# A three-layer graph attention network on one core: the destinations of the edges by one load of 16-bit integers, and the products for them two groups ahead

## The chip, the cores and the metric

The kernel runs on one core of a Trainium2 chip. Its engines are TensorE (PE, matrix products), VectorE (DVE), ScalarE (ACT), GpSimd (POOL) and SyncE (SP), which here only issues DMAs. The metric is the device time of one execution in microseconds; what is compared is the median of several runs.

## What is computed

A graph of 6250 nodes and 206250 edges, sorted by destination, goes through three layers of GATv2 attention; then come a residual, a normalisation and a last layer with means of the edges' attributes. The heart of a layer is this (`src`, `dst` are the ends of the edges):

```python
xl = (x @ Wl + bl).reshape(n, heads, outc)
e_feat = jax.nn.leaky_relu(xl[src] + (x @ Wr + br).reshape(n, heads, outc)[dst], NEG_SLOPE)
logits = jnp.einsum('ehc,hc->eh', e_feat, att)
m = jax.ops.segment_max(logits, dst, num_segments=n)
a = jnp.exp(logits - m[dst])
denom = jax.ops.segment_sum(a, dst, num_segments=n)
a = a / denom[dst]
out = jax.ops.segment_sum(xl[src] * a[:, :, None], dst, num_segments=n)
```

## The kernel before, in words

**Stages and items.** After a part that makes the first layer's tables, there are three stages, one for each layer. A stage walks over 62 items. An item is a chunk of 3328 edges (26 tiles of 128 edges, in seven groups of four tiles, the last group of two) against a window of 128 nodes. The functions `pipeline` and `edge_step`/`pe_step`/`act_step` lay three items over each other: in one step an item *opens* (its logits are made), the item before it *closes* (maxima, softmax weights, sums), and the next one *begins*. In stages 0 and 1 a fourth, the window that was closed last, is *turned* into the next layer's tables.

**What an item needs, by engine.**
- GpSimd gathers the rows `xl[src]`, 26 indirect DMAs, one for each tile (L729), into one of two buffers of `xl_g`. The gathers of item k+2 go into the buffer of item k, so the first of them waits for `msg_done[0]` of item k: for VectorE's first message (L1329) of the step that closes k.
- ScalarE makes two one-hot matrices. `S` (edge by node, L947 and L950) serves the sums. `ST` (node by edge) serves the products: L970 makes |dst - node| out of a PSUM bank, L972 makes relu(1 - that). There is one `ST`, not two.
- For `ST` each partition needs the destinations of all edges of the chunk. They lie in HBM as two digits in bf16 (`digit_tab`, made at the start by L1143 to L1147 and written back). SP loads the 2 x 3328 digits (L565), and TensorE spreads a group of 512 to all 128 partitions by a product with `digit_w` (L782, `spread_group`) into one of two banks, `spread_ps`.
- TensorE's products `ST^T x xr_w` (L792, `expand(g)`) fetch the transform of each edge's destination, a group of four tiles at a time, into one of two pairs of banks, `zp`. VectorE adds the gathered rows (L1230, `z`), which waits for `expanded[g]`; then come L1237, L1246 and L1260, which end in the logits.
- For the item that closes: `close("rows")` turns the logits (L799); VectorE runs scans over them (L1287, L1288: `runs`; then `carries`, and L1311, L1313: `maxima`), TensorE turns the maxima (L802), ScalarE takes the exponential (L987), VectorE makes the messages (L1329) group by group, and TensorE adds them up by node (L820, `sums`, and in stage 0 L812, the sums of the edges' attributes, 26 products an item). After the last of them VectorE merges the window's state (L1338 to L1364), with a rescaling by ScalarE (L1000) in the middle; in stages 0 and 1 it then normalises the row (L1372 to L1388).

**What sets the order.** Each engine's order is written out by hand in its step function; engines meet only in semaphores. On TensorE: close("rows"), `expand(0)`, spread(2), `expand(1)`, and so on; `expand(g)` stands in group g just ahead of the sums of that group, and a step ends with the spreads of groups 0 and 1 of the item that begins. ScalarE's one-hot for group g+2 stands in group g. `prepare` (L1217, L1218) on VectorE, in the last group, waits for the loads of the item that begins, and ScalarE and TensorE wait for it. SP loads item k+2 (`load_item`, L563 to L573) once item k has opened; the order of its DMAs is edges, dst_r, digits, node_row, xr_w, then the stores of the turned window.

## Time and profile before

| | us |
|---|---|
| median of 3 runs | 9403.54 (9361.42 to 9429.85) |
| profiled execution, its own time | 9469.12 |
| span of the profiled execution | 9467.3 |
| TensorE busy | 5357.4 (57%) |
| TensorE weight load busy | 4288.4 (45%) |
| VectorE busy | 5205.0 (55%) |
| ScalarE busy | 4267.0 (45%) |
| GpSimd busy | 4755.3 (50%) |

No engine is busy for more than 57% of the span, so what bounds the kernel is a chain through several of them, and waits have to be read. A row of a timeline gives the start in us, the duration in us, engine, line, operation, what is written and read, shapes, how many were merged, and in brackets the idle time of that engine just before and what ended it. "remote" there means that the trace found no work whose end released the wait. A product in 32-bit floats stands in the trace twice, as do its weights: "x8" of L792 are four tiles.

### The profile page before, as it was taken

Reading aid. Unit: us, or ns where it says so; the run is one execution under the profiler, and the core shown is the slowest. Engines: PE = TensorE matmul, PEld = TensorE weight load, DVE = VectorE, ACT = ScalarE, POOL = GpSimd, SP = SyncE. Lnnn points to the kernel's source line nnn. Section 1 sums busy time; section 2 is a strip of 40 time slices with the busy share of each in tenths; the row PEclk is TensorE's granted clock in tenths of the full one; section 3 lists DMA queues with packets and bytes.
Section 4 is the critical chain, followed back from the end, with each engine's and each line's share of the span. In section 5 each row is a group of like instructions: output and inputs, shape, how many; then the busy total and the mean of one; then the engine's idle time right before and its main releaser. Section 6 shows DMA issues by size and latency. Waiting matters only on the chain.

```text
span 9467.3 us, 112694 instructions
## 1 busy us (share of the span) xinstructions
PE 5357.4 (57%) x25478; PEld 4288.4 (45%) x25478; DVE 5205.0 (55%) x16313; ACT 4267.0 (45%) x10681; POOL 4755.3 (50%) x4843
## 2 busy tenths in 40 slices
PE   3666666666666664454545445454555555555556
PEld 2555555555554553343434334343444444444444
DVE  4555444554445554565556556565555555555556
ACT  2444333433334433444444444444445454545545
POOL 3454444444444444555555555554555656566650
PEclk6667666666666666666666666666666666666666
DMA  4222222222222222222222222222222222222221
GB/s 126 67 75 74 65 66 64 65 64 67 66 65 69 70 58 46 50 50 50 48 49 50 50 48 50 49 51 46 49 49 50 52 48 51 50 51 50 52 47 50
DMA packets 434509, 543.50 MB, mean 57 GB/s; under 512 B 138189, under 2 KB 327427, under 8 KB 434445
## 3 DMA queue, kind: packets, MB, share of 16 engines
q0 software_dynamic: 154752, 327.15, 15.3%
q1 hardware_dynamic: 279693, 215.65, 8.7%
q8 instruction: 22, 0.36, 0.0%
q14 instruction: 42, 0.34, 0.0%
HBM read 483.79 MB, written 58.58 MB: 57 GB/s over the span
## 4 chain that ended last, share of the span: by engine, by line
another core or an unknown queue 34%; DVE 26%; PE 18%; issue 11%; ACT 8%; DMA 1%; DVEq 1%; SPq 1%; POOL 1%; ACTq 0%; POOLq 0%
PE PS L820 6%; PE PS L792 5%; DVE z L1230 4%; DVE am L1237 4%; DVE msg L1329 3%; PE PS L812 3%; ACT dist L947 3%; ACT distT L970 2%; DVE relu_logit L1249 2%; DVE relu_logit L1246 1%; PE PS L782 1%; ACT S L950 1%; PE PS L771 1%; ACT ST L972 1%
## 5 line engine op out<-in xcount | busy, mean ns | idle before, releaser
L729 POOL DMA_INDIRECT xl_g<-xl_tab,edges x4836 | 4754.5, 983 | 4433.3 <-DVE msg L1329 2239.7
L970 ACT ACTIVATE distT<-PS,neg_node 128x512 f32<-128x512 f32 x1302 | 844.7, 649 | 4140.2 <-remote 1894.6
L1230 DVE TENSOR_TENSOR z<-PS,xl_g 128x528 f32<-128x528 f32 x1302 | 866.1, 665 | 3241.8 <-remote 2745.8
L792 PE MATMUL PS<-xr_w,ST 128*128 128x132 f32 x9672 | 2074.9, 378 | 465.6 <-ACT ST L972 255.2
L820 PE MATMUL PS<-msg,S 128*128 128x137 f32 x9672 | 1786.4, 337 | 839.4 <-DVE msg L1329 511.2
L792 PEld LDWEIGHTS PS<-xr_w,ST 128*128 128x128 f32 x9672 | 1878.1, 281 | 637.4 <-issue 313.6
L820 PEld LDWEIGHTS PS<-msg,S 128*128 128x128 f32 x9672 | 1552.6, 233 | 1047.7 <-issue 655.4
L947 ACT ACTIVATE dist<-node_row,neg_dst 128x128 f32<-128x128 f32 x4836 | 1534.6, 386 | 0.0
L782 PE MATMUL PS<-digits,digit_w 2*128 2x512 bf16 x1302 | 617.0, 499 | 594.3 <-DVE neg_dst L1218 352.6
L1237 DVE SCALAR_TENSOR_TENSOR am<-z,att_relu 128x512 f32<-128x512 f32 x1302 | 850.5, 653 | 14.1 <-DVE z L1230 5.1
L950 ACT ACTIVATE S<-dist 128x512 f32<-128x512 f32 x1302 | 780.5, 599 | 41.1
L972 ACT ACTIVATE ST<-distT 128x512 f32<-128x512 f32 x1302 | 780.3, 599 | 41.5
L1329 DVE TENSOR_TENSOR msg<-xl_g,msg 128x512 f32<-128x512 f32 x1302 | 792.3, 644 | 0.2 <-ACT msg L987 0.2
L812 PE MATMUL PS<-ea,S 128*128 128x96 f32 x3224 | 561.9, 330 | 112.4 <-issue 111.3
L812 PEld LDWEIGHTS PS<-ea,S 128*128 128x128 f32 x3224 | 507.2, 239 | 174.1 <-issue 166.5
L1246 DVE TENSOR_REDUCE relu_logit<-am 128x16 f32<-128x512 f32 x868 | 557.0, 642 | 18.2 <-DVE am L1237 1.2
L782 PEld LDWEIGHTS PS<-digits,digit_w 2*128 2x128 bf16 x1302 | 111.0, 97 | 839.0 <-issue 396.9
L770 PE MATMUL PS<-b_parts,ones_h 3*128 3x264 bf16 x124 | 46.3, 373 | 759.6 <-ACT t_hT L926 693.1
L802 PE MATMUL PS<-ident,seg_max 128*128 128x128 f32 x186 | 85.0, 457 | 539.4 <-DVE seg_max L1313 318.8
L770 PEld LDWEIGHTS PS<-b_parts,ones_h 3*128 3x128 bf16 x124 | 12.0, 97 | 814.2 <-ACT t_hT L926 745.8
L802 PEld LDWEIGHTS PS<-ident,seg_max 128*128 128x128 f32 x186 | 33.0, 178 | 623.9 <-DVE seg_max L1313 360.8
L799 PE MATMUL PS<-ident,logit 128*128 128x128 f32 x186 | 79.5, 428 | 375.4 <-issue 295.5
(227 smaller groups left out, 4198.1 us busy)
## 6 DMA issues: line engine op xcount, KB each, us to landing
xl_g<-xl_tab,edges POOLq DMA_INDIRECT x4836
ea<-edge_attr SPq DMA_DIRECT2D x124, 432.0 KB
ea<-edge_attr SPq DMA_DIRECT2D x62, 384.0 KB
xr_w<-xr_tab SPq DMA_DIRECT2D x186, 66.0 KB
dst_r<-dst_rows SPq DMA_DIRECT2D x186, 64.0 KB
node_row<-node_id SPq DMA_DIRECT2D x186, 64.0 KB
state<-t_new SPq DMA_DIRECT2D x126, 68.0 KB
st_old<-state SPq DMA_DIRECT2D x124, 68.0 KB
```

What stands on the lines that cost most here:

```text
L729: pool.indirect_dma_start(xl_g[:, q, t, :], None, xl_tab[stage][:, :], bass.IndirectOffsetOnAxis(idx[:, q, t:t + 1], 0))\
L782: pe.matmul(spread_ps[(q + g) % 2][:, 0:n], digit_w[:, :], digits[:, q, a:a + n], start=True, stop=True).then_inc(spread, 1)
L792: last = pe.matmul(zp[(q + g) % 2][:, n, :], ST[:, t, :], xr_w[:, q, :], start=True, stop=True)
L812: last = pe.matmul(ea_ps, S[:, q, t, :], ea[:, q, t, :], start=False, stop=False)
L820: last = pe.matmul(agg_ps, S[:, q, t, :], msg[:, t, :], start=t == 0 and stage > 0, stop=t == TILES - 1)
L947: last = act.activation(dist[:, (q + g) % 2, m, :], node_row[:, q, :], ACT.Abs, bias=neg_dst[:, q, t:t + 1])
L950: act.activation(S[:, q, GROUPS[g][0]:GROUPS[g][0] + n, :], dist[:, (q + g) % 2, 0:n, :], ACT.Relu, bias=1.0, scale=-1.0)\
L970: act.activation(distT[:, (q + g) % 2, 0:n], spread_ps[(q + g) % 2][:, 0:n], ACT.Abs, bias=neg_node[:, q:q + 1]).then_inc(spread_read, 1)
L972: act.activation(ST[:, GROUPS[g][0]:GROUPS[g][-1] + 1, :].rearrange("p t n -> p (t n)"), distT[:, (q + g) % 2, 0:n], ACT.Relu, bias=1.0, s ...
L1230: dve.tensor_tensor(out=z[:, (q + g) % 2, 0:n, :], in0=zp[(q + g) % 2][:, 0:n, :], in1=xl_g[:, q, a:a + n, :], op=ALU.add).then_inc(z_done ...
L1237: dve.scalar_tensor_tensor(am[:, (q + g) % 2, 0:n, :], z[:, (q + g) % 2, 0:n, 0:F], 0.0, att_relu[:, stage, :].unsqueeze(1).to_broadcast([ ...
L1329: dve.tensor_tensor(out=msg[:, a:a + n, 0:F].rearrange("p t (h f) -> p t h f", h=HEADS), in0=xl_g[:, q, a:a + n, 0:F].rearrange("p t (h f) ...
```

## The change

- `dst_all`, new: 128 partitions x 2 buffers x 3328 destinations as 16-bit integers. One DMA for each item, in the place of the load of digits, brings one row of 6656 bytes from HBM to all 128 partitions (852 KB written; the digits were 13 KB).
- The digits go: their table, its making at the start (L504, four VectorE instructions L1143 to L1147, two stores), `digit_w`, and TensorE's spreads (L782). ScalarE's L970 reads `dst_all` in SBUF instead of the bank.
- The two banks that come free (6 and 7) make a third pair for `zp`. `expand(g+2)` now stands in group g, and `expand` of groups 0 and 1 at the end of the step before, ahead of close("rows"). `expand(g)` waits for `z` three groups back.
- Since the spreads no longer hold ScalarE back, it waits for `expanded[g]` of the item before, so that `ST` isn't overwritten too early. Its `ST` of group 4 moves ahead of the exponential, and those of groups 5 and 6 go behind the `S` of groups 2 and 3.

The core of the diff:

```diff
-                sp.dma_start(digits[:, q, :], digit_tab[:, bass.ds(ch, 1), :].rearrange("w a e -> w (a e)")).then_inc(item_loaded[q], 16)
+                sp.dma_start(dst_all[:, q, :], dst_short[bass.ds(ch, 1), :].to_broadcast([P, CHUNK])).then_inc(item_loaded[q], 16)
...
-        zp = [flat[:, b * 1024:(b + 1) * 1024].rearrange("p (t f) -> p t f", t=4)[:, :, 0:XW] for b in range(2)]
+        zp = [flat[:, b * 1024:(b + 1) * 1024].rearrange("p (t f) -> p t f", t=4)[:, :, 0:XW] for b in (0, 1, 3)]
...
-                    def expand(g):
-                        q, v, use = opens
+                    def expand(item, g):
                         if g == 0:
                             pe.wait_ge(item_loaded[q], use * (16 * ITEM_DMAS))
                         pe.wait_ge(onehotT_done, v * NG - NG + g + 1)
-                        if g >= 2:
-                            pe.wait_ge(z_done[g - 2], v)
+                        if g >= 3:
+                            pe.wait_ge(z_done[g - 3], v + 1)
+                        else:
+                            pe.wait_ge(z_done[4 + (g + 1 - q) % 3], v)
                         for n, t in enumerate(GROUPS[g]):
-                            last = pe.matmul(zp[(q + g) % 2][:, n, :], ST[:, t, :], xr_w[:, q, :], start=True, stop=True)
+                            last = pe.matmul(zp[(q + g) % 3][:, n, :], ST[:, t, :], xr_w[:, q, :], start=True, stop=True)
                         last.then_inc(expanded[g], 1)
...
                     for g in range(NG):
-                        if opens and g == 0:
-                            expand(0)
-                            spread_group(opens, 2)
-                            expand(1)
...
+                        if opens and g + 2 < NG:
+                            expand(opens, g + 2)
+                        if turned and g < 2:
                             (turn_rows, turn_products)[g]()
...
                     if begins:
-                        spread_group(begins, 0)
-                        spread_group(begins, 1)
+                        expand(begins, 0)
+                        expand(begins, 1)
...
-                        act.activation(distT[:, (q + g) % 2, 0:n], spread_ps[(q + g) % 2][:, 0:n], ACT.Abs, bias=neg_node[:, q:q + 1]).then_inc(spread_read, 1)
-                        act.wait_ge(spread_read, done)
+                        act.activation(distT[:, (q + g) % 2, 0:n], dst_all[:, q, GROUPS[g][0] * P:GROUPS[g][0] * P + n], ACT.Abs,
+                                       bias=neg_node[:, q:q + 1]).then_inc(distT_done, 1)
+                        act.wait_ge(expanded[g], v)
+                        act.sem_inc(spacer, 1)
+                        act.wait_ge(distT_done, done)
```

How the instructions stand, at the two places that matter. The first is TensorE's order in the loop of stage 1, from the last sums of one step into the next step (one row of L792 or L770 with x4 is the product of a group; L799 or L777 turns the logits; ISA and REGISTER_ALU only set up waits). Before:

```order
L820 MATMUL PS<-msg,S 128x137 x6
L778 ISA
L782 MATMUL PS<-digits,digit_w 128x512 x2
L798 REGISTER_ALU
L799 MATMUL PS<-ident,logit 128x128
L787 ISA
L788 ISA
L792 MATMUL PS<-xr_w,ST 128x132 x4
L782 MATMUL PS<-digits,digit_w 128x512
L788 REGISTER_ALU
L792 MATMUL PS<-xr_w,ST 128x132 x4
```

The same place of the changed kernel:

```order
L798 MATMUL PS<-msg,S 128x137 x22
L763 ISA
L764 ISA
L770 MATMUL PS<-xr_w,ST 128x132 x4
L764 REGISTER_ALU
L770 MATMUL PS<-xr_w,ST 128x132 x4
L776 REGISTER_ALU
L777 MATMUL PS<-ident,logit 128x128
L764 REGISTER_ALU
L770 MATMUL PS<-xr_w,ST 128x132 x4
```

The turning of the logits stood ahead of both products and now stands behind them; three spreads are gone, and the product of group 2 follows at once. The second place is TensorE in stage 0, in the later groups of a step, where the attributes' sums (L812, in the changed kernel L790) stand between. Before:

```order
L820 MATMUL PS<-msg,S 128x137 x4
L788 REGISTER_ALU
L792 MATMUL PS<-xr_w,ST 128x132 x4
L782 MATMUL PS<-digits,digit_w 128x256
L812 MATMUL PS<-ea,S 128x96 x9
L820 MATMUL PS<-msg,S 128x137 x8
L788 REGISTER_ALU
L792 MATMUL PS<-xr_w,ST 128x132 x4
L812 MATMUL PS<-ea,S 128x96 x8
L820 MATMUL PS<-msg,S 128x137 x8
L792 MATMUL PS<-xr_w,ST 128x132 x2
L820 MATMUL PS<-msg,S 128x137 x6
```

And in the changed kernel:

```order
L770 MATMUL PS<-xr_w,ST 128x132 x4
L812 REGISTER_ALU
L785 MATMUL PS<-zeros,ones 128x233
L787 REGISTER_ALU
L790 MATMUL PS<-ea,S 128x96 x9
L796 REGISTER_ALU
L798 MATMUL PS<-msg,S 128x137 x4
L770 MATMUL PS<-xr_w,ST 128x132 x2
L790 MATMUL PS<-ea,S 128x96 x9
L798 MATMUL PS<-msg,S 128x137 x8
```

Counted from the attributes' first nine sums (the changed kernel's L790 x9; before, they stand just ahead of the first row shown), the products of group 5 stood behind 30 products of sums and those of group 6 (x2) behind 46. Now group 5 (the first row) stands ahead of them all and group 6 behind 13.

## Rows read from the trace of the kernel before

**Rows 1.** The page, its first line:

```profile
span 9467.3 us, 112694 instructions
```

**Rows 2.** The page, costliest groups: busy us, mean ns of one, idle before.

```profile
L729 POOL DMA_INDIRECT xl_g<-xl_tab,edges x4836 | 4754.5, 983 | 4433.3 <-DVE msg L1329 2239.7
L970 ACT ACTIVATE distT<-PS,neg_node 128x512 f32<-128x512 f32 x1302 | 844.7, 649 | 4140.2 <-remote 1894.6
...
L782 PE MATMUL PS<-digits,digit_w 2*128 2x512 bf16 x1302 | 617.0, 499 | 594.3 <-DVE neg_dst L1218 352.6
...
L972 ACT ACTIVATE ST<-distT 128x512 f32<-128x512 f32 x1302 | 780.3, 599 | 41.5
```

**Rows 3.** Waits of GpSimd in stages 0, 1, 2: us, times, longest.

```profile
POOL xl_g L729 <- DVE msg L1329: 1155.0, 61, 22.7
...
POOL xl_g L729 <- DVE msg L1329: 690.2, 60, 14.2
...
POOL xl_g L729 <- DVE msg L1329: 394.4, 60, 12.2
```

**Rows 4.** Timeline, stage 1, GpSimd: last gather of one item, first of next.

```profile
5041.31 0.94 POOL L729 DMA_INDIRECT xl_g<-xl_tab,edges  x1 [0.30 <-issue]
5053.00 1.35 POOL L729 DMA_INDIRECT xl_g<-xl_tab,edges  x1 [10.75 <-DVE msg L1329]
```

**Rows 5.** Timeline, the same stretch of stage 1, TensorE and VectorE:

```profile
5023.12 1.17 PE L792 MATMUL PS<-xr_w,ST 128*128 128x132 f32 x8
...
5027.59 0.42 DVE L1287 TENSOR_TENSOR_SCAN run_up<-row_pen,PS 128x128 f32<-128x128 f32 x1
...
5029.71 0.71 DVE L1230 TENSOR_TENSOR z<-PS,xl_g 128x528 f32<-128x528 f32 x1 [1.40 <-remote]
...
5044.10 0.71 DVE L1230 TENSOR_TENSOR z<-PS,xl_g 128x528 f32<-128x528 f32 x1 [6.50 <-remote]
...
5047.78 0.71 DVE L1230 TENSOR_TENSOR z<-PS,xl_g 128x528 f32<-128x528 f32 x1 [0.75 <-PE PS L792]
...
5051.51 0.68 DVE L1329 TENSOR_TENSOR msg<-xl_g,msg 128x512 f32<-128x512 f32 x1
```

**Rows 6.** Timeline, stage 0, VectorE, and GpSimd's first gather of next item:

```profile
2052.51 0.43 DVE L1230 TENSOR_TENSOR z<-PS,xl_g 128x264 f32<-128x264 f32 x1 [10.96 <-remote]
...
2053.80 0.15 DVE L1338 TENSOR_SCALAR some<-PS 128x1 f32<-128x1 f32 x1
...
2055.74 0.29 DVE L1355 TENSOR_TENSOR scaled<-st_old,rescale 128x128 f32<-128x128 f32 x1 [0.79 <-ACT rescale L1000]
...
2073.10 1.36 POOL L729 DMA_INDIRECT xl_g<-xl_tab,edges  x1 [20.59 <-DVE msg L1329]
```

**Rows 7.** Windows: us, busy (instructions) of PE, PEld, DVE, ACT, POOL; clock, DMA share, GB/s.

```profile
2018.00:2022.00 4.00, 4.00 (x23) 3.75 (x22) 0.96 (x2) 0.72 (x3) 3.08 (x4) 0.67 0.61 170
5044.00:5050.00 6.00, 5.43 (x22) 3.91 (x22) 5.01 (x14) 4.86 (x13) 0.00 (x0) 0.64 0.18 47
2028.00:2046.00 18.00, 11.75 (x42) 9.10 (x41) 3.06 (x6) 0.03 (x1) 12.91 (x14) 0.58 0.29 73
```

**Rows 8.** Stage 2: timeline of VectorE; and TensorE's wait, in all of stage 2.

```profile
8006.42 0.71 DVE L1230 TENSOR_TENSOR z<-PS,xl_g 128x528 f32<-128x528 f32 x1 [9.65 <-remote]
...
8009.26 0.70 DVE L1230 TENSOR_TENSOR z<-PS,xl_g 128x528 f32<-128x528 f32 x1
...
PE PS L792 <- ACT ST L972: 231.6, 46, 10.4
```

**Rows 9.** Loads: the slowest 320 KB load; timeline of SP's load of digits, `prepare`.

```profile
ea<-x_t SPq DMA_DIRECT2D x10, 320.0 KB, 8.3
...
5043.73 0.29 SPq L565 DMA_DIRECT2D digits<-digit_tab  x1
...
5068.45 0.15 DVE L1217 TENSOR_TENSOR neg_node<-neg_p,node_row 128x1 f32<-128x1 f32 x1
```

**Rows 10.** Timeline, start: the last of four VectorE instructions that make the digits.

```profile
37.86 1.02 DVE L1147 CAST S<-xl_g 124x1664 bf16<-124x1664 int32 x1
```

More of the change, by code:

```diff
@@ L181, in gnn_program @@
         st_new = sb("st_new", [P, 2, ROW])
-        digits = sb("digits", [2, 2, CHUNK], BF16)
-        digit_w = sb("digit_w", [2, P], BF16)
+        dst_all = sb("dst_all", [P, 2, CHUNK], I16)
         neg_p = sb("neg_p", [P, 1])
@@ L337, in gnn_program @@
         flag_done = sems("flag_done", 5)
-        spread = sem("spread")
-        spread_read = sem("spread_read")
+        distT_done = sem("distT_done")
         onehotT_done = sem("onehotT_done")
@@ L772, in turn_products @@
                             .then_inc(n_prod, 1)
-                    def spread_group(item, g):
+                    def expand(item, g):
                         q, v, use = item
-                        if g == 0:
-                            pe.wait_ge(negdst_done, v)
-                        elif g > 1:
-                            pe.wait_ge(spread_read, v * NG - NG + g - 1)
-                        a, n = GROUPS[g][0] * P, len(GROUPS[g]) * P
-                        pe.matmul(spread_ps[(q + g) % 2][:, 0:n], digit_w[:, :], digits[:, q, a:a + n], start=True, stop=True).then_inc(spread, 1)
-                    def expand(g):
-                        q, v, use = opens
                         if g == 0:
@@ L1076, in _ @@
             ch = Chain(dve, setup)
+            for g in range(NG):
+                dve.sem_inc(z_done[g], 1)
             dve.memset(zeros[:, :], 0.0)
```

59 lines of the change are left out of this document (16 added, 43 removed).

## The prediction

> **What bounds the kernel now.** First the groups of the page: GpSimd is busy for 4754.5 us with 4836 gathers and idle for 4433.3 us between them, 2239.7 of that for VectorE's first message of an item [rows 2]. Together that is 9187.8 of the span's 9467.3 us [rows 1, 2], so GpSimd's queue runs from end to end, and its time is the kernel's: (9187.8 - 2239.7) / 186 items = 37.4 us of an item's time is the gathers and their own pauses, which the change doesn't touch, and 2239.7 / 186 = 12.0 us is waiting. Only that second part can be won, and the waits by stage show where it is: 1155.0 us in stage 0, 690.2 in stage 1, 394.4 in stage 2, some 60 waits each [rows 3]: 19, 11.5 and 6.6 us.
>
> Next, what GpSimd waits for. In a timeline of stage 1 its last gather of an item ends at 5042.25, and the next starts 10.75 us later [rows 4]. In between VectorE goes from `z` of group 1 (5044.10) over `z` of group 2 (5047.78) to the message at 5051.51 [rows 5]. Ahead of it, it sat idle for 6.50 us, ended by "remote", though TensorE's eight records for this product are drawn at 5023.12 to 5024.29, twenty microseconds earlier [rows 5]. Everything else that `z` waits for was there (its gathers were made in the item before). So I read the drawn matmuls as issued, and their semaphores as arriving late, as long as GpSimd gathers. The windows say the same: while it gathers, 14 + 42 + 41 + 6 + 1 = 104 instructions start in 18 us, 5.8 a us, with TensorE never waiting for anybody; with GpSimd idle it is 71 in 6 us, 11.8 a us [rows 7]. From about ten to twenty microseconds after the first gather to about 1.5 us after the last the engines get on at half speed or less (the "slow stretch"), with TensorE's queue as the last to arrive. Then they run freely, and GpSimd waits until VectorE has reached the message. **The wait is therefore the work that is left between where VectorE stands when the gathers end, and the message.** In stage 0 it stands at `z` of group 6 (2052.51, after 10.96 us), and 20.6 us are left [rows 6]; in stage 2 at `z` of group 1 (8006.42, after 9.65 us) [rows 8].
>
> **The change part by part.**
>
> *The spreads go.* 1302 products of 0.5 us, 617.0 us of TensorE [rows 2]: seven an item, 3.3 us of an engine that isn't the bound but is what VectorE waits for in the slow stretch. An item of stage 2 issues 52 + 2 products in 32 bits, two records each and as many loads, so seven spreads with their weights are 14 of some 230 records. The trip TensorE, ScalarE, TensorE goes too: in stage 2 TensorE waited 231.6 us for `ST`, 3.7 an item [rows 8].
>
> *ScalarE reads SBUF.* L972, the same shape out of SBUF, takes 599 ns, L970 out of PSUM 649 [rows 2]: 0 to -0.05 us each, and ScalarE waits more than it works; nothing on the path. It gets one register instruction and one semaphore instruction more a group. The Trainium skill says otherwise (VectorE: DVE Perf Modes, the section on the TRN2 errata for SBUF sources: ScalarE pays 224 cycles plus the elements from SBUF, 172 from PSUM, at 1.2 GHz). By it each would cost 0.04 us more, 56 us in all, off the path too. This case's rows lean the other way.
>
> *One load of 852 KB.* Between its issue (5043.73, where the digits' load stands) and `prepare`, which waits for it in the same step (5068.45), lie 24.7 us in stage 1 [rows 9], and more in stage 0. Priced from the fastest stretch that I have, 170 GB/s beside gathers [rows 7]: 5.0 us; from the slowest load, 320 KB in 8.3 us [rows 9]: 22 us. Both fit, the latter barely. I take 0; the load falls into the free stretch, when hardly any other load is under way. The Trainium skill (DMA: Bandwidth & Descriptors, Bandwidth) has 1 MB in 6.15 us, from which I'd estimate 5 us; that changes nothing.
>
> *Order, stage 0.* `z` of groups 5 and 6 now have their products behind 0 and 13 products of sums in the place of 30 and 46, so VectorE is done with them early and stands, when the gathers end, at the first instruction that needs all sums (L1338). The path that is left then starts at 2053.80, not at 2052.51: -1.3 us. ScalarE, which started `ST` of the next item only after a spread, came late with the rescaling: -0.6 of the 0.79 us [rows 6]. The turning of the logits now stands behind two products, but VectorE has the merge and the normalising (some 5 us) ahead of it: 0. Sum **-1.9 us**, from -5 (the sums themselves end before the gathers) to 0.
>
> *Order, stages 1 and 2.* Two things pull against each other. `z` of group 2 finds its product ready: -0.75 us in stage 1 [rows 5], 0 in stage 2 [rows 8]. But `runs` (5027.59), which is done early now, has to wait for both products. From there to `z` of group 1 VectorE has 4.2 us of work (two scans 0.8, `z` 0.7, L1237 and L1246 1.3, `carries` 1.4), so the logits must be turned by 5044.1 - 4.2 = 5039.9 to be no later. When will they be? Between `z` of group 0 (5029.71) and of group 1 (5044.10) TensorE delivered one spread and four products: 14.4 / 5 = 2.9 us each [rows 5]. Before 5029.71 it had delivered, since the last sum, two spreads, the turning and four products, seven in all; the new order wants eight products and the turning, nine. Two more at 2.9: 5035.5, less what the three spreads saved in the groups before give. That is 4.4 us in time. So VectorE would reach `z` of group 1 at 5035.5 + 4.2 = 5039.7. The next thing it wants is group 2's product, four deliveries more: 5035.5 + 4 x 2.9 = 5047 in the slow stretch, which is after the gathers' end. So it stands between groups 1 and 2 when the gathers end. Bounds: it has done all of group 1, -3.7 us (stage 2: 8006.42 to 8009.26, -2.8); or it only starts at `runs`, +4.2 - 0.75 = +3.5 us (stage 2: +4.2). I take -1.3 in stage 1 (the 0.75 and half a microsecond) and **-1.5** in stage 2, where the 3.7 us of waiting for `ST` go besides.
>
> *The start.* Four VectorE instructions of 1.0 us [rows 10] go: -4 us; the loads around them are hidden by the first layer's rounds.
>
> *Sum.* 62 x (1.9 + 1.3 + 1.5) + 4 = 295 us, of the profiled execution's 9469 us: 9174. The median of the runs is 0.7% below that execution; scaled, **9110 us**, -3.1%.
>
> **The rivals.**
> 1. *A small gain of a few us an item* (the forecast): chance 0.52; its own range 8950 to 9300.
> 2. *The engines keep up.* If the spreads and the round trip were what kept TensorE behind, VectorE is a whole group further everywhere: 62 x (5 + 3.7 + 2.8) = 713 us, 8690 to 8850. For it: 3.7 us of waits for `ST` in stage 2. Against: in stage 0 TensorE had no such waits in the slow stretch and was slow all the same [rows 7]. Chance 0.13.
> 3. *Nothing measurable.* The slow stretch ends with the gathers whatever stands in TensorE's queue, and the point that VectorE reaches stays the same; only the start is won: 9400. GpSimd's waits, which come out alike from item to item, speak for it; chance 0.15.
> 4. *Slower: `runs` waits for the products of the next item.* In stages 1 and 2, if the turning of the logits leaves the slow stretch later than 5039.9 in the terms above, each us more costs 124 us. In full +3.5 and +4.2 us on 124 items, less 118 us from stage 0: +360, up to 9760; half of it, 9550, is likelier. In stage 2 there is no normalising to cover it. Chance 0.14.
> 5. *Slower: the load.* Above 24.7 us `prepare` is late, and ScalarE, TensorE and then the logits behind it; or its bytes hold up the first gathers and stores. 2 us an item would make 9480 and more. Chance 0.06.
>
> **How the numbers follow.** A measurement of this kernel can tell about 1% from no change. Faster by more: 1 and 2, 0.65. Within: 3, 0.15. Slower: 4 and 5, 0.20. The range leaves out the lower half of case 2 and about half of the slower ones: 8800 to 9500.
>
> **What would show it.** GpSimd's wait for L1329 falls from 2239.7 us to about 1950, by some 118, 80 and 93 us in the three stages. In stage 0 VectorE's long wait stands at L1338 (its new line), no more at `z` of groups 5 and 6. In stages 1 and 2 `z` of groups 0 and 1 follow each other without a wait, and the long one is in front of `runs` or at group 2; if it is `runs` and it ends with the gathers, case 4 is right. The page shows no L782, the load's landing shows case 5, and `distT` at 0.60 to 0.65 us, or 0.69, shows whether row or page was right. I am wrong at the root if TensorE's late semaphores have another cause than the gathers beside it, for instance the loads, which grow by 158 MB.

## The result, and the profile after

The changed kernel takes 10071 us (median; 10064 to 10091), beside 9417 us for the kernel before on the same chip: 1.071 times as long, 95% interval 1.065 to 1.076. The forecast was 9110. Its profiled execution has a span of 10074.5 us. The page, first line and groups (busy us, mean ns of one, idle before and its releaser):

```profile
span 10074.5 us, 110930 instructions
...
L713 POOL DMA_INDIRECT xl_g<-xl_tab,edges x4836 | 4697.1, 971 | 5095.5 <-DVE msg L1297 2906.5
...
L1306 DVE TENSOR_SCALAR some<-PS 128x1 f32<-128x1 f32 x186 | 29.4, 158 | 2285.9 <-remote 2153.8
L938 ACT ACTIVATE distT<-dst_all,neg_node 128x512 f32<-128x512 int16 x1302 | 884.0, 679 | 681.7 <-DVE neg_dst L1186 397.8
...
L1255 DVE TENSOR_TENSOR_SCAN run_up<-row_pen,PS 128x128 f32<-128x128 f32 x186 | 78.0, 420 | 1373.6 <-remote 1368.8
```

GpSimd waits 2906.5 us for VectorE's message (L1297, before L1329), 667 more than the 2239.7 of [rows 2]; its gathers and own pauses take 62 us less (6886 against 6948), and the first gather starts at 103.4 us, not at 121.3. So the loss of 607 us in the span lies in that wait. By stage (waits of GpSimd: us, times, longest), beside [rows 3]:

```profile
POOL xl_g L713 <- DVE msg L1297: 1187.9, 60, 23.4
...
POOL xl_g L713 <- DVE msg L1297: 967.9, 60, 16.7
...
POOL xl_g L713 <- DVE msg L1297: 750.7, 60, 12.8
```

That is +33, +278 and +356 us. VectorE's own waits, stage 1 and then stage 2:

```profile
DVE run_up L1255 <- remote: 529.8, 61, 27.6
DVE some L1306 <- remote: 394.3, 59, 11.2
DVE shifted L1287 <- PE PS L780: 143.8, 61, 2.6
...
DVE run_up L1255 <- remote: 795.8, 60, 15.5
DVE some L1306 <- remote: 592.0, 56, 13.2
```

In stages 1 and 2 VectorE hardly waits at `z` any more (5.7 and 3.8 us in all for what TensorE delivers; in stage 0 still 114.4). It waits at `some` (L1306, before L1338), the first instruction that needs all sums, at `run_up` (L1255), which needs the turned logits, and in stages 0 and 1 at `shifted` (L1287), which needs the turned maxima. One item of stage 2 in the timeline, GpSimd, TensorE and VectorE:

```profile
8129.15 1.02 POOL L713 DMA_INDIRECT xl_g<-xl_tab,edges  x1 [0.30 <-issue]
8131.30 0.94 POOL L713 DMA_INDIRECT xl_g<-xl_tab,edges  x1 [1.12 <-issue]
...
8154.32 0.94 POOL L713 DMA_INDIRECT xl_g<-xl_tab,edges  x1 [0.30 <-issue]
8167.97 1.35 POOL L713 DMA_INDIRECT xl_g<-xl_tab,edges  x1 [12.70 <-DVE msg L1297]
...
8132.03 0.41 PE L798 MATMUL PS<-msg,S 128*128 128x137 f32 x2 [0.47 <-issue]
8132.76 1.45 PE L770 MATMUL PS<-xr_w,ST 128*128 128x132 f32 x8 [0.33 <-issue]
8144.73 2.13 PE L770 MATMUL PS<-xr_w,ST 128*128 128x132 f32 x8 [10.53 <-issue]
8146.65 0.42 PE L777 MATMUL PS<-ident,logit 128*128 128x128 f32 x1
...
8142.09 0.16 DVE L1306 TENSOR_SCALAR some<-PS 128x1 f32<-128x1 f32 x1 [11.11 <-remote]
...
8157.11 0.42 DVE L1255 TENSOR_TENSOR_SCAN run_up<-row_pen,PS 128x128 f32<-128x128 f32 x1 [12.66 <-remote]
```

The block's first gather is at 8119.78. The last sums are issued at 8132.03 and reach VectorE at 8142.09, ten microseconds later. The product of group 1 is issued only then (8144.73), the turning behind it (8146.65), and `run_up` starts at 8157.11, 1.85 us after the last gather's end. From there it is 10.9 us to GpSimd's first gather of the next item (8167.97). Over the items of stage 2 `run_up` starts 37.3 us after the first gather (median; 37.3 to 37.4 for the middle eight tenths of them), and over those of stage 1 as well: nearly every item waits for the end of the gathers. In the kernel before the sums came at 14.0 us after the first gather in the median item of stage 2, now at 22.3. In stage 1 they come about when they did (17.4 us, before 17.5), but `run_up` starts at 37.3 there and not at 26.5.

Stage 0 tells less: when the same changed kernel was run and traced again (`after_again`, below), GpSimd waited 1313.7 us for the message there, in place of 1187.9, and 973.3 and 764.2 in stages 1 and 2. So the +33 us of stage 0 are inside what that stage varies by; the +278 and +356 us are far outside what the other two vary by.

### The profile page after: what moved, and what is told of

Same layout as the page of the kernel before. It is cut to its first block, busy times and chain, and to the rows that moved or that the text cites. A ratio compares the mean times of both kernels' runs of the same rounds, so it can differ in the third digit from the quotient of the medians.

```text
span 10074.5 us, 110930 instructions
## 1 busy us (share of the span) xinstructions
PE 4781.4 (47%) x24176; PEld 4163.2 (41%) x24176; DVE 5156.4 (51%) x16308; ACT 4306.5 (43%) x10681; POOL 4697.9 (47%) x4843
## 4 chain that ended last, share of the span: by engine, by line
another core or an unknown queue 31%; DVE 24%; issue 19%; ACT 13%; PE 11%; DMA 1%; POOL 1%; ACTq 0%; SPq 0%; DVEq 0%; POOLq 0%
PE PS L770 6%; DVE msg L1297 5%; ACT distT L938 4%; DVE am L1205 4%; ACT dist L913 4%; DVE z L1198 4%; ACT ST L943 3%; DVE relu_logit L1217 1%; PE PS L756 1%; DVE relu_logit L1214 1%; ACT S L916 1%; PE PS L798 1%; PE PS L790 1%; DVE logit L1228 1%
## 5 line engine op out<-in xcount | busy, mean ns | idle before, releaser
L713 POOL DMA_INDIRECT xl_g<-xl_tab,edges x4836 | 4697.1, 971 | 5095.5 <-DVE msg L1297 2906.5
L770 PE MATMUL PS<-xr_w,ST 128*128 128x132 f32 x9672 | 2339.2, 408 | 4430.1 <-ACT ST L943 2233.7
L770 PEld LDWEIGHTS PS<-xr_w,ST 128*128 128x128 f32 x9672 | 2027.9, 302 | 4784.9 <-issue 1749.9
L798 PE MATMUL PS<-msg,S 128*128 128x137 f32 x9672 | 1557.3, 313 | 313.6 <-issue 180.1
L798 PEld LDWEIGHTS PS<-msg,S 128*128 128x128 f32 x9672 | 1425.0, 218 | 388.0 <-issue 381.1
L1306 DVE TENSOR_SCALAR some<-PS 128x1 f32<-128x1 f32 x186 | 29.4, 158 | 2285.9 <-remote 2153.8
L938 ACT ACTIVATE distT<-dst_all,neg_node 128x512 f32<-128x512 int16 x1302 | 884.0, 679 | 681.7 <-DVE neg_dst L1186 397.8
L1297 DVE TENSOR_TENSOR msg<-xl_g,msg 128x512 f32<-128x512 f32 x1302 | 793.0, 645 | 0.2 <-ACT msg L960 0.2
L1255 DVE TENSOR_TENSOR_SCAN run_up<-row_pen,PS 128x128 f32<-128x128 f32 x186 | 78.0, 420 | 1373.6 <-remote 1368.8
L960 ACT ACTIVATE msg<-shifted 128x104 f32<-128x104 f32 x186 | 56.6, 304 | 1202.3 <-DVE shifted L1287 1202.3
L790 PE MATMUL PS<-ea,S 128*128 128x96 f32 x3224 | 516.2, 327 | 10.0 <-issue 9.4
L790 PEld LDWEIGHTS PS<-ea,S 128*128 128x128 f32 x3224 | 492.3, 240 | 49.2 <-issue 47.7
L892 ACT ACTIVATE t_hT<-PS,be_col,g_col 128x128 f32<-128x128 f32 x124 | 56.7, 458 | 1021.5 <-remote 860.0
L1217 DVE TENSOR_REDUCE relu_logit<-am 128x4 f32<-128x512 f32 x434 | 278.8, 642 | 8.5
```

Source lines behind the costliest of these rows:

```text
L713: pool.indirect_dma_start(xl_g[:, q, t, :], None, xl_tab[stage][:, :], bass.IndirectOffsetOnAxis(idx[:, q, t:t + 1], 0))\
L770: last = pe.matmul(zp[(q + g) % 3][:, n, :], ST[:, t, :], xr_w[:, q, :], start=True, stop=True)
L790: last = pe.matmul(ea_ps, S[:, q, t, :], ea[:, q, t, :], start=False, stop=False)
L798: last = pe.matmul(agg_ps, S[:, q, t, :], msg[:, t, :], start=t == 0 and stage > 0, stop=t == TILES - 1)
L938: act.activation(distT[:, (q + g) % 2, 0:n], dst_all[:, q, GROUPS[g][0] * P:GROUPS[g][0] * P + n], ACT.Abs, bias=neg_node[:, q:q + 1]).the ...
L1297: dve.tensor_tensor(out=msg[:, a:a + n, 0:F].rearrange("p t (h f) -> p t h f", h=HEADS), in0=xl_g[:, q, a:a + n, 0:F].rearrange("p t (h f) ...
```

## Experiments

The kernel before took a different time in each group of runs (9568, 9836, 9549, 9785 and 9377 us). The changed kernel was run in two groups only: 10071 us beside 9417, and 10181 beside 9549. So ratios are compared within a group, and where a comparison reaches over two groups the text says so. Gaps and arrival times "after the first gather" are medians over the items of a stage, from the trace of each kernel; a gap is GpSimd's idle time between two items.

**Group 1 (kernel before 9568 us): which part of the change costs.** `rows_first` puts the turning of the logits ahead of both products again:

```diff
                     if closes:
                         close("rows")
+                    if opens:
+                        expand(opens, 0)
+                        expand(opens, 1)
...
-                    if begins:
-                        expand(begins, 0)
-                        expand(begins, 1)
```

> The changed kernel, with one thing undone: the turning of the logits stands again ahead of the two products of the opening item, which move from the end of a step to behind it. Theory A (the order: `runs` waits for the turning, and that stands behind the products of groups 0 and 1): VectorE's wait ahead of `runs` (1368.8 us in the changed kernel) goes, GpSimd's gap falls from 16.3 to 13 to 14 us in stage 1 and from 12.6 to 7 to 8 in stage 2, stage 0 stays within 1 us; 62 x (2.8 + 5.1) = 490 us less than 10071, so 9580 (9450 to 9650). Theory B (the load: 158 MB more go through the DMA engines and keep TensorE's semaphores longer): the load is all there, so 10000 to 10080.

Measured: 10118 us, 1.060 (1.051 to 1.069). Neither: the load isn't it (below), and the order of the turning gives back nothing that can be told. The changed kernel wasn't run in this group; its times in two others, 10071 and 10181 us, lie on both sides of 10118, and the median item takes 52.1 us in stage 1 in all three, and in stage 2 47.6 us in place of the changed kernel's 48.2. VectorE's waits in stage 1, and the timeline of stage 2:

```profile
DVE some L1306 <- remote: 413.5, 57, 10.4
DVE shifted L1287 <- PE PS L780: 288.7, 61, 6.3
...
8206.59 0.16 DVE L1306 TENSOR_SCALAR some<-PS 128x1 f32<-128x1 f32 x1 [9.02 <-remote]
...
8209.23 0.42 DVE L1255 TENSOR_TENSOR_SCAN run_up<-row_pen,PS 128x128 f32<-128x128 f32 x1 [0.33 <-issue]
...
8223.75 0.71 DVE L1198 TENSOR_TENSOR z<-PS,xl_g 128x528 f32<-128x528 f32 x1 [13.78 <-remote]
```

`run_up` doesn't wait any more, but the next instruction that needs TensorE does, until the gathers end; and the sums are as late as before (23.0 us). In stage 1 the wait at `shifted` doubles (4.7 us an item): the turning of the maxima stands behind the product of group 4, that waits for ScalarE's `ST`, and ScalarE has the turned window's copies ahead of it.

`rows_between` leaves the product of group 0 at the end of a step and puts the turning between it and that of group 1:

```diff
                     if closes:
                         close("rows")
+                    if opens:
+                        expand(opens, 1)
...
                         expand(begins, 0)
-                        expand(begins, 1)
```

> The turning of the logits stands between the products of groups 0 and 1 of the opening item; the product of group 0 stays at the end of the step before. It asks what law TensorE's late semaphores follow. If each record costs about 0.7 us in the slow stretch (16 for the product of a full group): the sums arrive 22.3 us after the first gather as now, the turning 18 records and 12.6 us behind them, at 35; `runs` 2 us earlier than now, 9800 to 9900. If it is a delay of about 12 us from issue to semaphore, whatever stands between: the turning is issued with the sums and arrives with them, at 22 to 24 us; `z` of group 0 follows and the point reached is that of the kernel before, 9450 to 9650. Theory B: 10000 to 10080.

Measured: 1.061 (1.053 to 1.070). VectorE waits 682.8 us for `run_up` in stage 2, which starts 37.2 us after the first gather (34.4 in stage 1). A delay that counts no instructions has fallen; the count of records gave 35. `st1_ahead` moves one ScalarE instruction pair:

```diff
+                    if begins:
+                        onehotT(begins, 1)
                     if closes:
                         act.wait_ge(dmax_done, closes[1])
                         act.activation(rescale[:, :, :], dmax[:, :, :], ACT.Exp).then_inc(rescale_done, 1)
-                    if begins:
-                        onehotT(begins, 1)
```

> The changed kernel, with ScalarE's `ST` of group 1 of the item that begins ahead of the rescaling, not behind it. In the changed kernel that product is issued only after the trip from the sums' semaphore over VectorE's dmax and ScalarE's exponential. If TensorE's semaphores are late by a delay of about 12 us for each trip, products and turning are now issued with the sums and arrive 24 to 26 us after the first gather: 9450 to 9650. If each record costs 0.7 us: the sums at 22.3, two products and the turning are 34 records more, over 20 us, which is the end of the gathers, as now: 10040 to 10080 in stages 1 and 2, VectorE still waits ahead of `runs`. Theory B: 10070.

Measured: 10210 us, 1.070 (1.061 to 1.078), no better than the changed kernel's 10071 and 10181 us in other groups; its median items in stages 1 and 2 take 52.1 and 48.2 us, exactly as in the changed kernel.

`loads_only` is the kernel before with only the way of the destinations changed (dst_all loaded, ScalarE reads SBUF, no spreads; two pairs of banks, all orders as before). Against the changed kernel, on TensorE:

```diff
-        zp = [flat[:, b * 1024:(b + 1) * 1024].rearrange("p (t f) -> p t f", t=4)[:, :, 0:XW] for b in (0, 1, 3)]
+        zp = [flat[:, b * 1024:(b + 1) * 1024].rearrange("p (t f) -> p t f", t=4)[:, :, 0:XW] for b in range(2)]
...
                     for g in range(NG):
-                        if opens and g + 2 < NG:
-                            expand(opens, g + 2)
+                        if opens and g == 0:
+                            expand(opens, 0)
+                            expand(opens, 1)
+                        elif opens and g > 1:
+                            expand(opens, g)
...
-                    if begins:
-                        expand(begins, 0)
-                        expand(begins, 1)
```

> The kernel before with only the way of the destinations changed: dst_all by one load of 852 KB, no digits, no spreads, ScalarE reads SBUF; TensorE's and ScalarE's orders, two pairs of banks and the places of the products are those of before. Theory A (order): not slower than before; the spreads' records gone from ahead of `z`, 9250 to 9420. Theory B (the load): 9900 or more, nearly all of the loss.

Measured: 0.984 (0.974 to 0.994), and as `loads_again` in group 4 0.997 (0.994 to 0.999). The new load and the missing spreads (617 us of TensorE) together win 0 to 2% of the time; the two weren't run apart. The trace shows that the load is hidden: in the changed kernel `prepare` waits for loads 9.2 us in all. So none of the loss comes with the load; it comes with the orders and the third pair of banks.

> loads_only on another chip, as the measure for the runs beside it. It was 0.984 of before where before took 9568. If what it saves is the spreads' records in the gathers, 0.97 to 1.0.

**Group 2 (kernel before 9836 us): the orders one at a time, on loads_only.** `exp_behind_st` has ScalarE's new order; `products_ahead` has the products of groups 0 and 1 at the end of the step, with two pairs of banks; `lag_one_old_act` has three pairs, the turning first and `expand(g + 1)` in group g; `lag_two_max_first` has `expand(g + 2)`, and the turnings of logits and of maxima first. The last three against `loads_only`, each cut to its core on TensorE:

```diff
 products_ahead
-                        if opens and g == 0:
-                            expand(opens, 0)
-                            expand(opens, 1)
...
+                    if begins:
+                        expand(begins, 0)
+                        expand(begins, 1)
 lag_one_old_act
-                            expand(opens, g)
+                        if opens and g + 1 < NG:
+                            expand(opens, g + 1)
 lag_two_max_first
-                            expand(opens, g)
+                        if closes and g == 2:
+                            close("max")
+                        if opens and g + 2 < NG:
+                            expand(opens, g + 2)
```

> loads_only with one thing of the change more: ScalarE's order, the exponential behind `ST` of group 4 and the rest of its order as in the changed kernel. loads_only was 0.984 of the kernel before. If ScalarE's order is what costs (the exponential 1.3 us later, thus every message and GpSimd's start): 62 x 3 x 1.3 = 240 us, 1.01 of before. If it is TensorE's order: 0.98 to 0.99.

Measured: 1.000 (0.997 to 1.003), between the two. `loads_only` wasn't run in this group; beside its 0.984 and 0.997 in others, ScalarE's order costs 0.3 to 1.6%, at most a small part of the loss. The trace holds something else: although TensorE's order is that of before, the sums come late here too, at 20.6 us after the first gather in stage 2, with a gap of 12.3 us, almost that of the changed kernel. In `loads_only` it was 18.1 and 8.8 us. So early products aren't the only thing that makes the sums late; how often they are late changes from group to group for one and the same order (`loads_only` in stage 2: after more than 20 us in 27 of 60 items; in stage 1, after more than 16 us, 41 of 60 there and 59 of 60 in `loads_again`).

> loads_only with the products of groups 0 and 1 of the item that begins at the end of a step, ahead of the turning of the logits; two pairs of banks, all else as before. It is rival 4 of the prediction by itself: `runs` waits for both products. If that costs what the prediction has for it in full: +3.5 and +4.2 us in stages 1 and 2, up to 480 us more than loads_only, 1.03 of before. If the turning's place is worth no more than rows_first gave back (1% of the time): 0.99 to 1.0.

Measured: 1.022 (1.015 to 1.029). In stage 2 `run_up` waits 10.4 us an item (mean).

> Three pairs of banks and the load, ScalarE's order of before, the turning first; the product of group g+1 stands in group g, one group ahead of its place before and one behind that of the changed kernel. If products early in TensorE's queue make its semaphores late from an earlier point (sums at 22 us after the first gather in place of 14 to 20), half the way gives part of it: 1.02 to 1.05 of before. If only two groups ahead, with its idle time of 4 us ahead of GpSimd's start, does it: 0.98 to 1.00.

Measured: 1.024 (1.017 to 1.031); the sums come at 24.7 us in stage 2.

> rows_first with two things more undone: the turning of the maxima ahead of the product of group 4, and so ScalarE's exponential where it was before. VectorE's wait ahead of `shifted` (4.8 us an item in stage 1 of rows_first, 2.1 in stage 0) goes: 62 x 7 = 430 us less than rows_first if nothing takes its place, 1.015 of before. If the late sums are the cause, GpSimd's wait in stage 2 (no wait for `shifted` there) stays at 12 us, and the whole at 1.02 to 1.05.

Measured: 1.038 (1.031 to 1.045). The wait at `shifted` is gone and nothing is won: the sums now come at 28.2 us, and the gap in stage 2 is 12.6 us, as in the changed kernel. In this group each way of putting products ahead of the sums or of the turning costs 2 to 4% beside the kernel before and beside `exp_behind_st`, and none of the waits of VectorE is worth anything by itself, since behind it stands the next semaphore of TensorE, which comes with the end of the gathers.

**Group 3 (kernel before 9549 us): is it GpSimd?** `after_again` is the changed kernel.

> The changed kernel itself once more, beside the next ones, since the time of the kernel before has come out as 9417, 9568 and 9836 us on three chips, and ratios of different chips don't compare well. 10050 to 10200 us; its ratio is the measure for the other runs of this group.

Measured: 10181 us, 1.066 (1.061 to 1.071). `pause_after` adds one wait of GpSimd, in stages 1 and 2 (`agg_done` counts the sums done, and starts at 2 here):

```diff
                         for t in range(TILES):
...
+                            if t == 8 and stage > 0:
+                                pool.wait_ge(agg_done, v)
+                                pool.sem_inc(spacer, 1)
```

> The changed kernel; in stages 1 and 2 GpSimd also waits, ahead of the ninth gather of an item (11.5 us after the first), for the sums of the item that closes. Theory (TensorE's semaphores are late because GpSimd gathers): with GpSimd idle the sums' semaphore comes 13 to 14 us after the first gather, not at 17.4 and 22.3; GpSimd loses 2 to 3 us there and the item gains them back and more, since merge, rescaling, `ST`, products and turning start 4 to 8 us earlier: gaps of 16.3 and 12.6 us fall by 5 or more, 9700 to 9900. Rival (TensorE is late for another reason, its own queue or its order): the sums come at 22.3 all the same, and GpSimd loses 11 us more in each item: 10500 and more.

Measured: 9412 us, 0.987 (0.982 to 0.991): one wait more on the engine that sets the time takes 7.5% off it. Timeline of stage 2, GpSimd's eighth and ninth gather, then VectorE:

```profile
7764.43 1.01 POOL L716 DMA_INDIRECT xl_g<-xl_tab,edges  x1 [0.30 <-issue]
7767.92 0.94 POOL L716 DMA_INDIRECT xl_g<-xl_tab,edges  x1 [2.48 <-PE PS L802]
...
7767.05 0.16 DVE L1310 TENSOR_SCALAR some<-PS 128x1 f32<-128x1 f32 x1 [0.65 <-PE PS L802]
...
7771.10 0.42 DVE L1259 TENSOR_TENSOR_SCAN run_up<-row_pen,PS 128x128 f32<-128x128 f32 x1 [1.60 <-PE PS L781]
...
7790.76 0.33 DVE L1291 TENSOR_TENSOR shifted<-logit,PS 128x104 f32<-128x104 f32 x1 [11.95 <-remote]
```

GpSimd's idle time there grows from 1.12 to 2.48 us. The sums come 11.9 us after the first gather, not 22.3, `run_up` at 16, not 37.3, and the gap in stage 2 falls from 12.7 to 2.8 us. VectorE now waits at `shifted`, which is behind three more groups of products on TensorE.

`pause_loads` is the same pause on `loads_only`; `pauses_loads` adds two more, ahead of the 17th gather for `expanded[1]` and of the 25th for `expanded[2]` of the next item:

```diff
+                            if t in (16, 24) and stage > 0:
+                                pool.wait_ge(expanded[t // 8 - 1], v + 1)
+                                pool.sem_inc(spacer, 1)
```

> loads_only with the same pause of GpSimd ahead of the ninth gather, in stages 1 and 2. There the sums come at 14 us in some items and at 17 to 24 in others, and the item is 3 to 6 us longer with the late ones. Theory (gathers): all come at 13 to 14, 1 to 3 us an item less than without, some 200 us, 0.96 to 0.98 of before. Rival: GpSimd waits longer, above 1.0.

Measured: 0.967 (0.963 to 0.972), inside the range, but only half of the reason holds. In stage 1 the sums come at 13.2 us and the median item takes 44.3 us (46.6 in `loads_only`, another group). In stage 2 they come at 19.3, and the item takes 44.9 us in place of 44.6: GpSimd sits at the pause for 5.1 us and the gap between two items is gone (0.3 us). The sums' semaphore isn't held there; it comes 0.3 us after their last product was issued. But the messages that the sums need end only 17.8 us after the first gather, so the wait for VectorE has moved from the gap into the pause.

> pause_loads with two pauses more, in stages 1 and 2: ahead of the 17th gather for the product of group 1 of the next item, ahead of the 25th for that of group 2. Each lets TensorE deliver what it holds back. If what is held back comes within 2 us once GpSimd is idle, VectorE stands a group or two further when the gathers end (gap under 3 us) and GpSimd has lost 3 to 5 us in the pauses: 0.95 to 1.0 of before. If TensorE needs longer than that, the pauses cost more than the gap gives back: above 1.0.

Measured: 0.949 (0.944 to 0.955).

**Group 4 (kernel before 9785 us): how far it reaches.** `pause_before` is the kernel before with the one pause. `pauses_all` is `pauses_loads` without `stage > 0` in its conditions, so with its pauses in stage 0 too, `pauses_all_two` the same pauses on `lag_two_max_first`.

> The kernel before, unchanged but for GpSimd's pause ahead of the ninth gather in stages 1 and 2, for the sums of the item that closes. In it the sums come at 14 us in most items, at 17 to 23 in the others. If the held semaphores are a matter of the gathers and not of the change, the late ones become early here too: 0.965 to 0.99. If only the changed orders suffer: 0.995 to 1.01.

Measured: 0.963 (0.960 to 0.967). The kernel before had the same loss, but not in every stage. GpSimd's waits in stages 1 and 2:

```profile
POOL xl_g L732 <- DVE msg L1333: 413.7, 58, 15.7
POOL xl_g L732 <- PE PS L824: 177.3, 60, 13.2
...
POOL xl_g L732 <- PE PS L824: 453.9, 60, 14.3
...
POOL xl_g L732 <- DVE msg L1333: 23.1, 11, 6.3
```

In stage 1 the sums come at 13.4 us and the median item takes 44.4 us, beside 47.2 in `loads_again` of the same group. In stage 2 the wait for the message is nearly gone, but the pause costs 453.9 us, the sums come at 19.4 us (again because the messages end late, at 16.5), and the item takes 45.0 us beside 45.4. The kernel before wasn't traced in this group; in the trace of [rows 8] its median item of stage 2 took 41.9 us without any pause. So the gain of one pause is shown for stage 1, and none for stage 2 of the old orders.

> pauses_loads with its three pauses in stage 0 too, where the sums (52 products and 26 of the attributes) come at 37 us, at the gathers' end, and GpSimd then waits 20 us. If TensorE is held by the gathers there as well, it is done with the sums 4 to 8 us after GpSimd stops, at 16 to 20 us; merge, normalising and the next item's opening then lie beside the rest of the gathers, and the 17 us of the gap shrink to under 8: 62 x 5 = 300 us less than pauses_loads, 0.91 to 0.93. If TensorE is simply late there by its work, the pause costs what the gap gives back: 0.945 to 0.96.

Measured: 8848 us, 0.904 (0.901 to 0.907), the fastest of all. In stage 0 (waits of GpSimd, then a timeline of VectorE and GpSimd):

```profile
POOL xl_g L719 <- PE PS L805: 443.6, 60, 10.3
...
POOL xl_g L719 <- DVE msg L1302: 64.5, 29, 2.3
...
1346.51 0.16 DVE L1311 TENSOR_SCALAR some<-PS 128x1 f32<-128x1 f32 x1 [0.21 <-PE PS L805]
...
1347.36 0.94 POOL L719 DMA_INDIRECT xl_g<-xl_tab,edges  x1 [6.96 <-PE PS L805]
...
1375.74 1.36 POOL L719 DMA_INDIRECT xl_g<-xl_tab,edges  x1 [2.26 <-DVE msg L1302]
```

The sums of stage 0, 78 products, come at 16.7 us in place of 37.3, for a pause of 7 us; the wait for the message falls from 1202 us (`loads_again`) to 64.5. The gain over `pauses_loads` (9045 us) is all in stage 0, 45.9 us an item in place of 55.8. Stages 1 and 2, whose code is the same in both, take 45.5 and 44.7 us an item here and 41.5 and 39.8 there, in another group; the record doesn't show why.

> The same three pauses in all stages, on lag_two_max_first: three pairs of banks, products two groups ahead, the turnings of logits and maxima ahead of them. If the products' place does harm by itself, it stays 2 to 5% behind pauses_all. If the harm was only that the sums came late, the third pair is worth what the change wanted (`z` finds its product ready, 1 to 2 us an item): level with pauses_all or 1 to 3% ahead of it.

Measured: 0.917 (0.915 to 0.920), 1.5% behind `pauses_all`. An item takes 52.1 us against 45.9 in stage 0, but 43.9 against 45.5 in stage 1 and 40.6 against 44.7 in stage 2. So in this group the products two groups ahead are ahead outside stage 0. That they bring what they were made for isn't shown: `pauses_loads`, with the old order of products and the same three pauses in stages 1 and 2, took 41.5 and 39.8 us an item in group 3, less than both of these kernels. A kernel with one order in stage 0 and the other in the rest wasn't tried.

**Group 5 (kernel before 9377 us): idle time alone, and the count of products.** `idle_after` is the changed kernel; GpSimd waits there until the eighth gather has landed, so far only for the seventh:

```diff
+                            if t == 8 and stage > 0:
+                                pool.wait_ge(gathered[SET_OF[7]], v * 16)
+                                pool.sem_inc(spacer, 1)
```

> The changed kernel; in stages 1 and 2 GpSimd waits ahead of the ninth gather until the eighth has landed (so far it waits there only for the seventh), which makes it idle 1.2 us longer and has nothing to do with the sums. If idle time of GpSimd by itself lets TensorE's semaphores through: near pause_after (which started its ninth gather 1.2 us later too), 9400 to 9600. If only the wait for the sums works, because it holds GpSimd until they are through: sums that are issued after the idle time are late as before, 10050 to 10200.

Measured: 9303 us, 0.992 (0.989 to 0.996). GpSimd's eighth and ninth gather, and VectorE:

```profile
7678.04 1.01 POOL L716 DMA_INDIRECT xl_g<-xl_tab,edges  x1 [0.30 <-issue]
7681.57 0.94 POOL L716 DMA_INDIRECT xl_g<-xl_tab,edges  x1 [2.52 <-DMA xl_g<-xl_tab,edges]
...
7680.67 0.16 DVE L1309 TENSOR_SCALAR some<-PS 128x1 f32<-128x1 f32 x1 [0.77 <-PE PS L801]
```

No wait for the sums, and they come at 12.0 us all the same: 1.4 us more of idle time do it. One thing isn't told apart: while GpSimd rests, the DMAs of its gathers land (here the eighth's by the wait itself, and the rest in `pause_after` is nearly as long, 2.3 and 2.4 us in the median items of stages 1 and 2). So it may be GpSimd's own rest or that of its DMAs which lets the semaphores through; no run separates the two. `half_products` leaves out half of the products (VectorE sets the banks to zero once, at the start):

```diff
-                        for n, t in enumerate(GROUPS[g]):
+                        for n, t in enumerate(GROUPS[g][:len(GROUPS[g]) // 2]):
```

> The changed kernel with half of the products ST^T x xr_w left out (the first two of the four tiles of a group are made, one of the last two), nothing in their place; VectorE, ScalarE and GpSimd do the same work on stale sums. Between GpSimd's first gather and the sums' end stand the products of groups 5 and 6, now 12 records instead of 24, and 8 instead of 16 for each later product. If TensorE, once held, gets on by a number of instructions a us (0.7 us each), the sums come 8 us earlier in stage 2, at 14 us instead of 22, and `runs` is free before the gathers end: 9400 to 9700. If it is a delay that doesn't count instructions, the sums stay at 20 to 22 us and the time at 9950 to 10180.

Measured: 9711 us, 1.038 (1.031 to 1.044), just above the first band. Timeline of stage 2, VectorE and the last gather:

```profile
7943.78 0.16 DVE L1307 TENSOR_SCALAR some<-PS 128x1 f32<-128x1 f32 x1 [7.54 <-remote]
...
7953.06 0.42 DVE L1256 TENSOR_TENSOR_SCAN run_up<-row_pen,PS 128x128 f32<-128x128 f32 x1 [6.97 <-remote]
...
7959.72 0.94 POOL L713 DMA_INDIRECT xl_g<-xl_tab,edges  x1 [0.31 <-issue]
```

The sums come at 18.8 us (median), 3.5 earlier for 12 records fewer, and `run_up` at 33, inside the gathers. So the number of TensorE's instructions does count, but by an estimate from these two numbers the sums lose 0.3 us a record, not 0.7.

## Why the prediction was wrong

*The frame held.* GpSimd's queue is the time, and what can be won or lost is its wait, which is the work left for VectorE when the gathers end. The load (rival 5) brought no loss, as forecast. That TensorE's semaphores are held while GpSimd gathers was only read from the trace; now `pause_after` and `idle_after` show it, by a change to GpSimd's queue alone. The cause of the loss as a whole is shown that far: with 1.4 us more of rest in stages 1 and 2 the changed kernel is at 0.992 of before. Beside `pause_loads` of the same group `pause_after` is still 2% behind (9412 against 9240 us). In the traces that lies in stage 0, where neither pauses (3599 against 3356 us, from first gather to first gather of the next stage); stages 1 and 2 together are even shorter with the new order. So what the new order lost there against the old one goes with the pause; what it costs in stage 0 was not tried by itself. Which part of the new order makes the semaphores later, and how, is open.

*Rival 4 came true, and more than in full*: +278 and +356 us in stages 1 and 2, where it had 3.5 x 62 = 217 and 4.2 x 62 = 260. The step that failed is the count in "Order, stages 1 and 2", in three places.
1. It took the first seven of nine deliveries at the pace that they had before (from the last sum at 5020.21 to 5029.71, 1.4 us each) and charged only the two added ones at 2.9 us. That term is mis-sized in both stages. The forecast had 15.3 us from the last sum to the turned logits (5035.5 - 5020.21). In stage 1, where the sums come as before, it is 19.9 (17.4 to 37.3), and it ends there only because the gathers do. In stage 2 the sums themselves come late, 22.3 us after the first gather in place of 14.0, and what is issued behind them starts from there.
2. It overlooked ScalarE's queue. `ST` of group 1 stands behind the rescaling, which waits for the sums, so the product of group 1 can't be issued beside them. By my own price of 2.9 us, four deliveries and the turning behind 8144.73 end at 8159, past the gathers' end at 8155.3. This alone would have made rival 4 the forecast. But `st1_ahead` shows that it isn't a cause to be undone by itself.
3. It treated the places of VectorE's waits as if one could be taken away. `rows_first` and `lag_two_max_first` each remove one, and gain nothing that can be told, as the next one ends with the gathers too.

*A term was missing.* The turning of the maxima now stands behind the product of group 4: 137.9 us of waits at `shifted` in stage 0, 143.8 in stage 1. The part on the order named only what moved ahead of the logits. By the trace this is what took stage 0's -118 away: `some` is where VectorE stands at the gathers' end, as forecast, but -1.3 - 0.6 is met by +2.2. No run shows it by itself, and the sign of the +33 is within what stage 0 varies by.

*Small terms.* The start gave 17.9 us, not 4 (the first gather at 103.4 us, not at 121.3). `distT` takes 679 ns, not the 600 to 650 I took from L972: reading 16-bit integers from SBUF is 30 ns slower than reading 32-bit floats from the bank (649). From the table of the Trainium skill (VectorE: DVE Perf Modes, the section on the TRN2 errata: 224 against 172 cycles at 1.2 GHz) I'd estimate 43 ns; the trace agrees in sign, and gives 30. My row was another function (L972 is the relu), and a bad stand-in. It decided nothing.

*Rival 3* ("the slow stretch ends with the gathers whatever stands in the queue") was the right picture with the wrong sign: the point that VectorE reaches didn't stay, it moved back to `run_up`.

## What to carry over

When an engine runs from end to end and the others look idle, ask what its work does to the others' semaphores before moving their instructions: here 1.4 us more of idle time on the engine that sets the time took 5 us off an item in stage 1 and 8 in stage 2 (means of `idle_after` beside `after_again`, of two groups), while reordering the engine that came late made it later. Where a stretch is slow for everything that needs one engine, count the trips through that engine from the moment that its inputs exist, and follow each input back through the other engines' queues; two added products beside seven is not the right question. A change that only moves waits should be tried at the place where their release comes from, not at the waits. And read a gain stage by stage: a pause pays only as long as the engine that pauses is the one that sets the time (`pause_before` in stage 2: 453.9 us of pause, no gain).

## What the runs showed of the hardware

- While GpSimd issues indirect gathers back to back (one every 1.25 us), TensorE's semaphores arrive late in stages 1 and 2, in some items of every kernel without the pause: from the issue of the last product of the sums to VectorE's `some` it is 0.3 us at the least and 20 us at the most (the latter in `products_ahead`; the changed kernel in stage 2: 7.9 to 12.2, median 10.0). For `run_up` of the changed kernel the hold ends 1.85 us after the last gather. An idle time of 2.5 us of GpSimd after eight gathers, in place of 1.1, brings the sums from 22.3 to 12 us; the median from issue to `some` is then 0.3 us.
- In the trace's semaphore times TensorE's last three of the item shown arrive together (8157.05, 8157.08 and 8157.18), though their matmuls are issued over 2.0 us. ScalarE's plain semaphore instructions issued at 8144.58, 8147.26 and 8150.26 arrive in the same burst, while semaphores that its ACTIVATEs raise come within 0.02 us of their end. It looks as if semaphores raised in these two ways take different paths, of which GpSimd's gathers crowd one; this is a guess that no run tests.
- Open: what the held semaphores wait for, why the sums come still later with products ahead of them (stage 2 of group 2: 20.6 us with TensorE's order of before, 22.7, 24.7 and 28.2 in `products_ahead`, `lag_one_old_act` and `lag_two_max_first`), and why the kernel before takes 9377 to 9836 us from one group of runs to the next. The items of `loads_only` in stage 2 take 42 us in the median where the sums come within 15 us of the first gather, and all but one of them 44.5 to 48 us where they come after 20, so part of that spread can be how often they are late.
